# Split q and k through DRAM scratch, with pair units in the layer without masks

## What was changed

The split parts are written once per half of a cycle into two DRAM tensors that hold seven rows for every row of q and k (six parts and the shift), with three writes for each of q and k and two of shifts: 14 writes a cycle. A round then reads its heads with four DMAs of 56 partitions by two pairs by 1024 tokens. The middle layer uses units of two banks in a ring of three, as the causal layers do, and its values follow four units behind instead of two. The row normalisation and the copy of the normalised rows move from GpSimd to VectorE, and the maxima of cycle 4 (taken only if the gains are over a limit) are placed in the experts stage.

```diff
-Q_PARTS = (LO, MID, HI, HI, HI, MID)
-K_PARTS = (HI, HI, HI, MID, LO, MID)
+Q_RUNS = ((0, 1, LO, 1), (1, 3, MID, 1), (3, 6, HI, 1))
+K_RUNS = ((0, 1, HI, 1), (1, 3, HI, 2), (3, 6, HI, 3))
...
-                    if not causal:
-                        stream += [(r, n, h) for h in range(HH)]
-                    elif w > GW // 2:
+                    if w > GW // 2:
...
-            for k in range(0, len(stream), 3):
-                some = stream[k:k + 3]
-                plan.units.append(Unit(k // 3 % 2 * 3, len(some), GW, [(*x, j, 0, GW) for j, x in enumerate(some)]))
...
-        lag = 4 if causal_of(r) else 2
+        lag = 4
...
+            def write(k, a, w):
+                sp.wait_ge(s["qs_ready"], 4 * k + 2 * a + w + 1)
...
+                for lo, hi, part, parts in (Q_RUNS, K_RUNS)[w]:
+                    source = QS[k % 2][:, w, part:part + parts, tokens]
+                    if parts < hi - lo:
+                        source = source.broadcast_to([P, hi - lo, GW])
+                    sp.dma_start(of[k % 2, :, lo:hi, tokens], source).then_inc(written, 16)
...
+                for hh in range(2):
+                    sp.dma_start(E_[SLOT * hh:SLOT * hh + D * SLOTS, par, :, :],
+                                 heads[hg, hh, :, :, :].rearrange("p r t -> r p t")).then_inc(copied[par], 16)
+
+            for k in range(CYCLES):
+                for a in range(2):
+                    for w in range(2):
+                        write(k, a, w)
+                sp.wait_ge(s["sh_ready"], k + 1)
...
+                for part in range(2):
+                    sp.dma_start(shifts[:, part, :], SH[k % 2][H * part:H * (part + 1), :]).then_inc(written, 16)
+                sp.wait_ge(written, 16 * WRITES * (k + 1))
+                for r in range(HGS * k, HGS * (k + 1)):
+                    if r >= 2:
+                        sp.wait_ge(s["s_ready"], plan.last_unit[r - 2, len(STEPS[causal_of(r - 2)]) - 1] + 1)
+                    for w in range(2):
+                        read(r, w)
...
+                    if (r, turn) == (0, 0):
+                        normalise(k, 0)
+                    if (r, turn) == (0, 2):
+                        normalise(k, 1)
+                    if (r, turn) == (0, 3):
+                        copy_rows(k, 0)
+                    if (r, turn) == (1, 1):
+                        copy_rows(k, 1)
```

More of the change, by code:

```diff
@@ L44 @@
 SLOT = 64
-SLOTS = 8
 HI, MID, LO = 0, 1, 2
-Q_PARTS = (LO, MID, HI, HI, HI, MID)
-K_PARTS = (HI, HI, HI, MID, LO, MID)
+Q_RUNS = ((0, 1, LO, 1), (1, 3, MID, 1), (3, 6, HI, 1))
+K_RUNS = ((0, 1, HI, 1), (1, 3, HI, 2), (3, 6, HI, 3))
 SHIFT = 6
-N_COPIES = 2 * 2 * len(Q_PARTS)
-N_SHIFTS = 4
+SLOTS = 7
+N_READS = 4
+WRITES = 4 * 3 + 2
 FFN_COLS = {}
@@ L130, in make_plan @@
             causal = LAYERS[layer][1]
-            stream, ring = [], 0
+            ring = 0
             for r in range(layer * B * HGS, (layer + 1) * B * HGS):
@@ L209, in fill_order, with build @@
     return index, bank, before
-def build(nc, x_in, w_attn_in, w_ffn_in, rows_in, gains_in, rope_in, ident_in, out):
+def build(nc, x_in, w_attn_in, w_ffn_in, rows_in, gains_in, rope_in, ident_in, q_rows, k_rows, out):
     ctx = ExitStack()
@@ L253, in build @@
         QS = [sb(f"QS{k}", [P, 2, 3, T], BF16) for k in range(2)]
-        SHt = sb("SHt", [P, TB, HGS, HH, 2], BF16)
+        SHt = sb("SHt", [P, TB, 2, HGS, HH], BF16)
         SH = [sb(f"SH{k}", [2 * H, T], BF16) for k in range(2)]
@@ L307, in build @@
         s = {n: sem(n) for n in SEMS}
+        constant = sem("constant")
+        written = sem("written")
         copied = [sem(f"copied{k}") for k in range(2)]
-        shifted = [sem(f"shifted{k}") for k in range(2)]
         ffn_sems = {B - 1: {n: sem(f"f0_{n}") for n in FFN_SEMS}, CYCLES - 1: {n: sem(f"f1_{n}") for n in FFN_SEMS}}
@@ L382, in _ @@
             sp.wait_ge(cleared, 5)
-            for r in range(NR):
-                k, hg, par = r // HGS, r % HGS, r % 2
[L385 to L400, removed]
+            for k in range(2):
+                sp.dma_start(q_rows[k, :, SHIFT, :], EQ[:, 0, 0, :]).then_inc(constant, 16)
+                sp.dma_start(k_rows[k, :, SHIFT, :], EK[:, 0, 0, :]).then_inc(constant, 16)
@@ new lines, in write @@
+            def write(k, a, w):
+                sp.wait_ge(s["qs_ready"], 4 * k + 2 * a + w + 1)
+                if a == 0 and w == 0 and k >= 2:
+                    for par in range(2):
+                        sp.wait_ge(copied[par], 16 * N_READS * HGS * (k - 1) // 2)
+                of = (q_rows, k_rows)[w]
+                tokens = slice(a * GW, (a + 1) * GW)
+                for lo, hi, part, parts in (Q_RUNS, K_RUNS)[w]:
[3 more added lines that the diff above has]
+                    sp.dma_start(of[k % 2, :, lo:hi, tokens], source).then_inc(written, 16)
@@ new lines, in read @@
+            def read(r, w):
+                k, hg, par = r // HGS, r % HGS, r % 2
+                E_, of = ((EQ, q_rows), (EK, k_rows))[w]
+                heads = of[k % 2, :, :, :].rearrange("(g p h d) s t -> g h p (d s) t", g=HGS, p=2, h=2)
+                for hh in range(2):
[6 more added lines that the diff above has]
+                sp.wait_ge(s["sh_ready"], k + 1)
+                if k == 0:
+                    sp.wait_ge(constant, 16 * 4)
+                shifts = q_rows[k % 2, :, SHIFT, :].rearrange("(h d) t -> h d t", d=D)
+                for part in range(2):
[6 more added lines that the diff above has]
+                        read(r, w)
@@ L410, in _ @@
             over_limit = []
+            t_free = s["t_free"]
             def fill(what):
@@ L452, in fill, with maxima @@
                 ins.then_inc(s["t_ready"], 1)
-            def maxima(k, units):
+            def maxima(k, *read):
                 m, done = maxima_of(k)
                 causal = LAYERS[k // B][1]
-                if units:
-                    pe.wait_ge(s["exp_done"], units)
                 with pe.If(over_limit[0 if causal else 1]):
+                    for signal, value in read:
+                        pe.wait_ge(signal, value)
                     with pe.Fori(0, HGS) as hg:
@@ L518, in scores @@
                     if n == 0 and h == 0:
-                        pe.wait_ge(copied[r % 2], 16 * N_COPIES * (r // 2 + 1))
-                        pe.wait_ge(shifted[r % 2], 16 * N_SHIFTS * (r // 2 + 1))
+                        pe.wait_ge(copied[r % 2], 16 * N_READS * (r // 2 + 1))
                     c, i, off, _ = STEPS[causal_of(r)][n]
@@ L541, in attend @@
                         if what and what[0] == "KT" and what[2] == 1:
-                            maxima(what[1], u + 1)
+                            maxima(what[1], (s["exp_done"], u + 1))
             def experts(k):
@@ L598, in beside @@
                         fill((BESIDE[g, place][:-1], B, int(BESIDE[g, place][-1])))
+                    if k == B - 1 and (g, place) == max(BESIDE):
+                        maxima(B, (s["hid_act"], g * N_ACT + taken[12][1]), (s["hid_dve"], (g + 1) * N_DVE),
+                               (s["oe_used"], g * E), (t_free, fill_index["KT", B, 1] + 1))
                 x_transpose(0, 0)
@@ L635, in _ @@
             pe.wait_ge(cleared, 9)
-            maxima(0, 0)
+            maxima(0)
             attend(0)
@@ L640, in _ @@
             end_stage(pe, 2)
-            maxima(B, plan.run_units[0][1])
             attend(1)
@@ L800, in settle @@
                 dve.wait_ge(s["small"], small)
-            marks = {"rows_ready": 0, "ri_ready": 0, "qs_ready": 0, "sh_ready": 0}
+            marks = {"rows_ready": 0, "ri_ready": 0, "sh_ready": 0}
             def mark(name):
@@ L867, in rows_3, with normalise, copy_rows @@
                 marks["rows_ready"] += 1
+            def normalise(k, a):
+                if a or k:
+                    dve.wait_ge(s["t_ready"], fill_index["X", k - (a == 0), 1 - a] + 1)
+                if a == 0:
+                    settle()
+                    dve.wait_ge(s["rows_ready"], k + 1)
+                for j, t in enumerate(range(TB * (k % B) + G * a, TB * (k % B) + G * (a + 1))):
+                    ins = v.tensor_scalar(hn[:, j, :], x_all[:, t, :], cl["mean"][:, t, :], cl["hr"][:, t, :],
+                                          ALU.subtract, ALU.mult)
+                ins.then_inc(s["hn_ready"], 1)
+            def copy_rows(k, a):
+                if not LAYERS[k // B][1]:
+                    return
+                for t in range(TB * (k % B) + G * a, TB * (k % B) + G * (a + 1)):
+                    step(v.tensor_scalar(h0_all[:, t, :], x_all[:, t, :], cl["rstd"][:, t, :], cl["nmr"][:, t, :],
+                                         ALU.mult, ALU.add))
             def reduce_half(k, a):
@@ L921, in drain @@
                     if k >= 2:
-                        for par in range(2):
-                            dve.wait_ge(copied[par], 16 * N_COPIES * HGS * (k - 1) // 2)
+                        dve.wait_ge(written, 16 * WRITES * (k - 1))
```

(30 more changed lines are left out.)

## The computation

```python
scores = jnp.einsum('bhtd,bhsd->bhts', qh, kh) * scale + 1.0      # middle layer, no mask
attn = jax.nn.softmax(scores, axis=-1)
y = jnp.einsum('bhts,bhsd->bhtd', attn, vh)
...
scores = jnp.einsum('bhqd,bhkd->bhqk', q, k) * HD ** (-0.5)       # first and last layer
scores = jnp.where(causal[None, None], scores, -jnp.inf)
attn = jax.nn.softmax(scores, axis=-1)
...
x = x + 0.5 * _L0_ffn_ref(_layernorm(x, axis=-1), ...)
x = x + _L0_attn_ref(_layernorm(x, axis=-1), ...)
x = x + 0.5 * _L0_ffn_ref(_layernorm(x, axis=-1), ...)
```

## Baseline

| what | value |
|---|---|
| time, median of 3 (lowest to highest) | 1785.1 us (1782.61 to 1785.16) |
| the profiled execution: its own time, its span | 1784.74 us, 1783.0 us |
| PE, ACT, DVE, POOL busy | 1509.7, 1276.1, 820.5, 300.0 us |
| PE and ACT busy in 180 to 300 us (causal) | 97.33 and 91.44 of 120 us, granted clock 0.93 |
| PE and ACT busy in 780 to 900 us (no masks) | 111.60 and 109.42 of 120 us, granted clock 0.99 |
| eight exponentials of 128x1024 back to back, at 108.44 us | 6.72 us |
| hardware DMA queue in 140 to 180 us | 1552 packets, 1.59 MB, 18.0% of 16 engines |
| POOL, first normalisation, on the chain at 12.36 us | 3.14 us |

### Its profile

The page is one execution under the profiler, slowest core; times in us unless marked ns, Lnnn a source line. Parts: engine busy times, 40 slices in busy tenths (PEclk is TensorE's granted clock), DMA queues, the critical chain, the costliest instruction groups (busy, mean ns, idle before and its releaser), DMA issues.

```text
span 1783.0 us, 28029 instructions
## 1 busy us (share of the span) xinstructions
PE 1509.7 (85%) x10368; PEld 545.1 (31%) x10368; DVE 820.5 (46%) x2142; ACT 1276.1 (72%) x1420; POOL 300.0 (17%) x429
## 2 busy tenths in 40 slices
PE   3486869687999986989999989989787777889999
PEld 2121212112666551212212211212222221156666
DVE  5464645444465760241342341335746463444544
ACT  0386868696565446989989989988677777855654
POOL 6131212100001221221221211202122220000000
PEclk8698989898999998999999999999998898989999
DMA  2111111120000001101101101101111112100000
GB/s 101 38 38 36 40 30 40 27 45 9 1 1 1 1 10 28 33 18 30 31 20 31 26 20 32 24 20 44 30 39 28 42 27 45 27 1 13 13 12 12
DMA packets 40538, 47.47 MB, mean 27 GB/s; under 512 B 19504, under 2 KB 19760, under 8 KB 40240
## 3 DMA queue, kind: packets, MB, share of 16 engines
q1 hardware_dynamic: 40368, 45.21, 10.7%
HBM read 4.51 MB, written 2.10 MB: 4 GB/s over the span
## 4 chain that ended last, share of the span: by engine, by line
PE 56%; SPq 14%; DVE 10%; ACT 9%; issue 8%; DMA 2%; POOL 1%; ACTq 0%; DVEq 0%; POOLq 0%
PE PS L508 18%; PE PS L579 14%; SPq L393 13%; PE PS L524 11%; ACT probs L708 8%; PE PS L591 5%; PE PS L427 3%; DVE oT L987 2%; SPq L399 1%; DVE probs L1023 1%; PE PS L432 1%; DMA EQ<-SH 1%; DVE QS L936 1%; PE PS L563 1%; PE PS L422 1%
## 5 line engine op out<-in xcount | busy, mean ns | idle before, releaser
L708 ACT ACTIVATE probs<-PS 128x1024 f32<-128x1024 f32 (+3 forms) x982 | 1025.6, 1134 | 244.0 <-PE PS L524 238.8
L508 PE MATMUL PS<-probs,V 128*9 128x512 f32 (+3 forms) x5120 | 616.2, 553 | 76.1 <-DVE probs L1023 34.4
L524 PE MATMUL PS<-EQ,EK 64*128 64x512 bf16 (+3 forms) x2560 | 421.5, 365 | 148.7 <-DMA EQ<-SH 93.2
L524 PEld LDWEIGHTS PS<-EQ,EK 64*128 64x128 bf16 x2560 | 98.9, 95 | 659.1 <-ACT probs L708 397.6
L742 ACT ACTIVATE probs<-PS 128x512 f32<-128x512 f32 x208 | 122.0, 597 | 148.0 <-PE PS L579 147.4
L1020 DVE TENSOR_TENSOR probs<-probs,seen 128x512 f32<-128x512 f32 (+1 forms) x148 | 91.6, 630 | 231.2 <-ACT probs L708 231.2
L1356 POOL TENSOR_SCALAR hn<-x_all,mean,hr 128x128 f32<-128x128 f32 x96 | 79.3, 839 | 640.0 <-DVE marked L810 258.1
L987 DVE STREAM_TRANSPOSE oT<-PS 128x512 f32<-128x512 f32 x96 | 68.8, 717 | 243.2 <-PE PS L508 243.2
L508 PEld LDWEIGHTS PS<-probs,V 128*9 128x9 f32 x5120 | 79.0, 89 | 292.2 <-issue 208.8
L579 PE MATMUL PS<-probs,w_ffn 128*128 128x512 f32 x320 | 147.4, 600 | 0.0
L579 PE MATMUL PS<-QS,w_ffn 128*128 128x512 f32 x288 | 140.7, 617 | 0.0
(11 more groups left out here) (124 smaller groups left out, 974.3 us busy)
## 6 DMA issues: line engine op xcount, KB each, us to landing
EQ<-QS SPq DMA_DIRECT2D x576, 32.0 KB, 2.0
EK<-QS SPq DMA_DIRECT2D x576, 32.0 KB, 2.0
EQ<-SH SPq DMA_DIRECT2D x192, 4.0 KB
x_all<-x_in SPq DMA_DIRECT2D x4, 512.0 KB, 7.0
x_out<-x_all SPq DMA_DIRECT2D x8, 256.0 KB, 2.3
w_ffn<-w_ffn_in SPq DMA_DIRECT2D x1, 1794.0 KB, 10.5
w_attn<-w_attn_in SPq DMA_DIRECT2D x1, 256.0 KB, 10.4
w_ffn<-w_ffn_in SPq DMA_DIRECT2D x1, 192.0 KB, 3.2
```

What stands on the lines that cost most here:

```text
L508: ins = nc.tensor.matmul(O_sums[BLOCK * h:BLOCK * h + D + 1, off:GW], V[:, k % 2, i, HH * (r % HGS) + h, :], probs[:, slot, col:col + GW - ...
L524: ins = nc.tensor.matmul(PS[:, unit.bank + j, col:col + w], EK[rows_of, r % 2, pair, i * P:(i + 1) * P], EQ[rows_of, r % 2, pair, c * GW + ...
L708: nc.scalar.activation(probs[:, unit.slot:unit.slot + unit.banks, 0:unit.width], PS[:, unit.bank:unit.bank + unit.banks, 0:unit.width], AC ...
```

## Forecast, written ahead of the run

TensorE was taken as bound by its own work except at cycle starts, where it waits for SyncE's copies. Savings of about 45, 7, 2 and 10 us (about 64), perhaps 5 lost, 0 to 10 from units: 1722 us, range 1690 to 1760.

## Measured

New time over old: 0.9342, so faster.

| | us |
|---|---|
| before, median of 4 runs (lowest to highest) | 1784.08 (1782.61 to 1785.16) |
| after, median of 4 runs (lowest to highest) | 1666.16 (1664.37 to 1669.81) |
| ratio, 95% interval | 0.9342 (0.9324 to 0.9360) |

What follows compares the result with a forecast made beforehand.

Steps and rivals of the forecast that it cites:

- the 10 us: Waits for copies inside rounds and at the middle layer's starts: the change saves some 10 us there.
- The seven causal starts: Starts of the seven later causal cycles: most of TensorE's wait for copies goes, about 45 us.
- The path from the last split to the first scores: At a causal cycle's start: 13 to 14 us from split to scores, 6 to 7 less than before.
- The rate behind it: DMA queue at a cycle's start: about 220 GB/s when full, giving transfers of 3.5 and 4.2 us.
- The nine issues: SyncE behind the last split: nine issues at 0.63 us each take 5.7 us.
- The very start: First wait for copies, 27.8 us before the change: 7 us saved there.
- 37.4 us of idle time labelled "issue": TensorE, before the scores' line: part of this idle time is likely the same wait for copies.
- The units' term: Middle layer: three units in flight may remove a few of TensorE's gaps, 0 to 10 us.
- the way to slower that the forecast feared most: Exponentials don't overlap, 1.05 us each, and the DRAM round trip equals the 28 issues: near 1805 us; slower had chance 0.07.
- ScalarE doesn't become the limit: Middle layer: pair units take 0.84 us each, 1.68 us a four-head step, below TensorE's 2.02 us.
- VectorE's added work: 160 small operations added on VectorE cost perhaps 5 us through later masks.
- the first normalisation on VectorE: At the start: doing the first normalisation on VectorE saves 2 us.

Runs made afterwards that it cites:

- run 217: Not a follow-up run: in "while the writes run 217" the number is the queue's rate in GB/s during the writes, in the changed kernel.

## Afterwards

### Why the prediction was wrong

**The main cause was seen, and sized too small.** What the change is worth is above all the end of 28 DMA issues in series on SyncE behind a cycle's last split. With the old copies put back alone the kernel took 1751.35 us instead of 1666.16, so they are 85.2 of the 117.9 us. That it is the issues and not the bytes is shown by halving the bytes of those copies in the same number of DMAs: 1750.69 us, no difference. The forecast named this mechanism and gave it 62 us (45 us for seven later causal starts, 7 us for the very start, 10 us for waits inside rounds and at the starts of the layer without masks). Against what the old copies cost by cycle, these terms stand as follows.

- The term furthest off is the 10 us. Inside the rounds of the two last causal cycles, which no start follows, the copies cost 8.7 us, and in the first three cycles without masks 16.9 us: 25.6 us together. The forecast read that layer from the trace before the change, where TensorE waited for copies only at the first of its cycles (14.2 us; 6.4 after). Without the other idle time it reached the later starts earlier: with the old copies alone it waited 11.98 us at the first of these cycles and 3.27, 4.42 and 1.91 us at the three behind it, where the trace before shows no wait for copies.
- The seven causal starts were six. The trace before has six such waits inside the causal blocks, of 5.7 to 8.4 us, 41.4 us in all; the first causal cycle behind the layer without masks had none, and its start is worth 0.6 us. The six are worth 53.5 us, 7.6 to 10.4 each, and not 6.4. The half clock behind such a wait was left out. With the old copies TensorE waits 7.21 us at the start of the second cycle, and its next eight products take 1.89 us where they otherwise take 1.04. The Trainium skill, TensorE: Matmul & The Clock Gate, section The HAM clock gate, tells of two states, 1.2 and 2.4 GHz, with the lower one behind idle time; the trace agrees at this start, with a granted clock of 0.50 from 163 to 166 us before and 1.00 from 147 to 150 us after.
- The path from the last split to the first scores was forecast at 13 to 14 us, 6 to 7 less than before. It is 11.2 us against 20.5 before, 9.3 less. The rate behind it was right: 220 GB/s were taken, and while the round's reads run the queue moves 215, while the writes run 217. The nine issues took 5.1 us against 5.7. By the forecast's own parts (5.7 us of issues, 3.5 and 4.2 us of transfers and two landings of 2 us, 17.4 us in series) some 4 us were hidden by overlap; measured, 6 us are. It was enough that TensorE waits 0.27 us there.
- The very start was about right: 5.7 us for the copies against 7.

The two rates are read from these stretches of the profile after (us, busy time by engine, granted clock, share of the DMA engines, GB/s):

```profile
142.50:146.80 4.30, 4.30 (x41) 0.95 (x42) 1.34 (x6) 4.30 (x7) 0.00 (x0) 1.00 0.72 215
137.00:141.00 4.00, 3.93 (x28) 0.75 (x24) 2.25 (x7) 2.44 (x3) 0.00 (x0) 0.50 0.66 217
```

**A second part was taken for the first.** The forecast read 37.4 us of idle time labelled "issue" before the scores as likely the same wait for copies, and gave the moved wait ahead of the untaken branch nothing. It is worth 20.8 us: with that wait alone put back the kernel took 1686.99 us and this idle time rose from 20.0 to 38.1 us. The wait stood behind the projection of the last k, for exponentials that nothing outside the untaken branch needs. With it put back TensorE stood idle 4.46 us at the first such place in the layer without masks and ran its next products at half clock; with it inside the branch it stood idle 1.90 us there and ran them at full clock. In the causal cycles the clock behind these places is half either way.

**The units' term was a miss in size and in reason.** The forecast was 0 to 10 us; with three-bank units and their shorter distance put back the kernel took 1686.03 us, so it is 19.9 us. It was right that exponentials overlap when they follow one another, so the way to slower that the forecast feared most, pair units at 1.05 us each without overlap, did not come. But the step "ScalarE doesn't become the limit" was wrong. Its price of 0.84 us for a pair unit came from a line of eight exponentials that mixes shapes: by shape they are five of 1024 elements, two of 768 and one of 512. Pair units in a row after, and three-bank units in a row before, in the layer without masks:

```profile
827.41 20.37 ACT L730 ACTIVATE probs<-PS 128x1024 f32<-128x1024 f32 x22
871.38 14.11 ACT L708 ACTIVATE probs<-PS 128x1536 f32<-128x1536 f32 x10 [0.75 <-PE PS L524]
```

A pair unit takes 0.93 us, or 1.85 us for a step of four heads, and the layer now runs at 1.89 us a step (30.3 us for a round of 16). A three-bank unit took 1.41 us, 1.88 us a step: ScalarE's pace hardly changed. What changed is that it seldom lacks scores: its idle time fell from 31.0 to 6.7 us in 340. It is now busy 463 of 472 us there, so ScalarE is the limit of that layer. The distance of four units is a needed part: with pair units and a distance of two the kernel took 1696.93 us, slower than with three-bank units, and TensorE waited 44.0 us, in 157 places, for exponentials.

**VectorE's added work costs less than the 5 us forecast.** With the row work back on GpSimd the kernel took 1664.27 us against 1666.16, no difference that can be measured. The 2 us that the forecast gave the first normalisation on VectorE are not seen either.

### What to carry to other kernels

Small DMAs on one queue have a price in series that bytes and the share of the DMA engines don't show: count the issues between the last producer and the first consumer, and trade them for bytes when the engines are mostly idle. Read idle time labelled "issue" ahead of a branch as a possible wait in front of code that is skipped, and move such waits inside. When a unit is made smaller, keep the distance between producer and consumer in work, not in units; and take the rate of back-to-back operations from groups that are split by shape.

### What the runs showed of the hardware

- A DMA with few large rows out of 16 partitions took 0.59 us to issue on SyncE, at 32 KB as at 16 KB, and 0.63 us passed from one issue to the next. A read of 224 KB took about 0.42 us (two in 0.84 us) and three writes of 128 to 384 KB 1.35 us. So the issue did not grow with the bytes. The Trainium skill says in DMA: Bandwidth & Descriptors, section Issuing engines are not separate DMA queues, that the time a sequencer takes to initiate a DMA is usually small relative to the DMA itself; here one issue was under a third of the 2.0 us from issue to landing, and 28 of them in a row were 18 us and the longest part of the path.
- The round trip through DRAM was short: the three writes of 128 to 384 KB behind the last split landed in 2.0 to 2.9 us, and the four reads of a round, 896 KB, were in place 6.7 us after the first was issued (141.06 to 147.71 us), moved at about 215 GB/s.
- TensorE's clock: behind 3.93 and 7.21 us of waiting it ran at half, and in the layer without masks behind 1.90 us at full speed. In the causal cycles it ran at half behind 2.54 to 2.95 us too, and behind 1.73 us at 135.47 us, where the granted clock had been 0.50 already from 132 us on. What decides between the two was not looked for.
